# Gated linear attention on one core: the last unit's transpose, the scaling of the output weights, and the scores of keys and queries

**Profile.** How to read it: one execution, slowest core, us unless ns; L and a number is a source line. 1 busy time by engine, 2 the same in 40 slices (tenths; PEclk the granted TensorE clock), 3 DMA queues, 4 the chain that set the end, 5 groups by cost and what they waited for, 6 DMA issues and landing times. The chain is left out here.

```text
span 4165.1 us, 85056 instructions
## 1 busy us (share of the span) xinstructions
PE 4072.7 (98%) x30264; PEld 3085.3 (74%) x30264; DVE 3052.9 (73%) x6678; ACT 2275.9 (55%) x5934; POOL 1534.7 (37%) x1702
## 2 busy tenths in 40 slices
PE   7999999999999999999999999989999999999998
PEld 5787787777777777777777777767777777777775
DVE  4555545555488888888888887778888788878885
ACT  1222222222267666666666666656666666666663
POOL 2222222222234433333434433344444344444435
PEclk8999999999999999999999999999999999999999
DMA  4001000010433333333333344334344334344333
GB/s 140 28 28 33 20 30 22 28 33 14 146 88 92 85 95 99 86 91 82 100 85 86 95 131 126 87 108 105 100 106 110 105 104 114 101 115 113 101 97 92
DMA packets 756039, 356.10 MB, mean 85 GB/s; under 512 B 464032, under 2 KB 687264, under 8 KB 755616
## 3 DMA queue, kind: packets, MB, share of 16 engines
q1 hardware_dynamic: 719520, 295.42, 26.8%
q10 hardware_dynamic: 36096, 55.24, 4.6%
HBM read 214.39 MB, written 136.08 MB: 84 GB/s over the span
## 5 line engine op out<-in xcount | busy, mean ns | idle before, releaser
L1071 PE MATMUL bank<-xtile,wt 128*128 128x259 f32 x4096 | 1057.4, 391 | 6.1 <-PEq L654 2.5
L1071 PEld LDWEIGHTS bank<-xtile,wt 128*128 128x128 f32 x4096 | 733.5, 191 | 129.7 <-issue 32.4
L1458 ACT ACTIVATE xyinv<-bank 128x512 f16<-128x512 f32 x768 | 441.1, 593 | 333.7 <-PE bank L1401 332.9
L1695 PE MATMUL bank<-wot,xnt 128*128 128x512 f32 x1024 | 535.5, 613 | 21.1 <-POOL wot L1684 10.9
L1075 PE MATMUL bank<-wt,xtile 128*128 128x512 f32 x1024 | 516.3, 608 | 0.0
L1101 DVE SCALAR_TENSOR_TENSOR vraw<-bank,taps,vraw 128x256 f32<-128x256 f32 x768 | 363.8, 478 | 51.8 <-ACT vraw L1094 36.1
L1434 DVE TENSOR_TENSOR wlev<-bank,mask 128x256 f16<-128x256 f32 x768 | 306.7, 413 | 117.8 <-PE bank L1401 116.2
L442 PE MATMUL bank<-hb,wt 128*128 128x128 f32 x2816 | 375.2, 277 | 11.8 <-POOL hb L412 6.4
L442 PEld LDWEIGHTS bank<-hb,wt 128*128 128x128 f32 x2816 | 349.1, 193 | 34.3 <-issue 21.5
L1376 POOL TENSOR_TENSOR kend<-ktok,gts 128x256 f32<-128x256 f32 x256 | 157.6, 636 | 567.5 <-issue 567.3
L1351 POOL TENSOR_TENSOR ltm<-ltm,mask 128x512 f32<-128x512 f32 x128 | 159.6, 1247 | 447.8 <-DVE ltm L1339 447.8
(11 more groups left out here) (184 smaller groups left out, 8746.4 us busy)
## 6 DMA issues: line engine op xcount, KB each, us to landing
v_scratch<-vraw SPq DMA_DIRECT2D x64, 512.0 KB, 3.2
vtok<-v_scratch SPq DMA_DIRECT2D x512, 64.0 KB, 2.0
x_scratch<-tq SPq DMA_DIRECT2D x512, 64.0 KB, 1.9
xnt<-x_scratch SPq DMA_DIRECT2D x512, 64.0 KB, 2.4
grows<-row_scratch ACTq DMA_DIRECT2D x126, 256.0 KB, 3.5
k_scratch<-kraw SPq DMA_DIRECT2D x32, 512.0 KB, 3.8
ktok<-k_scratch SPq DMA_DIRECT2D x256, 64.0 KB, 2.0
b_scratch<-kraw SPq DMA_DIRECT2D x256, 64.0 KB, 1.8
```

The source lines that it names most:

```text
L1071: j = pe.matmul(b_p[:, 0:WIN], wt[:, k, c:c + P], xtile[:, par, k, :], **st)
L1458: act.activation(dst, b_inv[p][:].rearrange("p (a h b s) -> p a h b s", a=2, h=HEADS, s=z), ACT.Copy).then_inc(s[f"xy_sb{p}"], 1)
L1695: i = pe.matmul(b_o[:], xnt[:, h], wot[:, h], start=(h == 0), stop=(h == GV - 1))
```

**Old kernel.**

- median of 3 runs: 4161.9 us (4154.44 to 4163.88)
- the profiled execution: 4166.92 us, span 4165.1 us
- mean granted TensorE clock: 0.993
- TensorE matmuls busy: 4072.7 us (98%), 30264 instructions
- VectorE busy: 3052.9 us (73%)
- ScalarE busy: 2275.9 us (55%)
- GpSimd busy: 1534.7 us (37%)

**Computes.**

```python
x = L0_attn_hidden_states                     # (4, 1024, 512) f32
xn = _layernorm(x)
s = attention(xn)                             # gated delta rule, below
g = silu(feed_forward(xn))                    # routed feed forward, 1408 wide
return x + s * g

# attention: 8 heads of keys and queries, 16 heads of values, all 128 wide
q, k, v, z = xn @ w_qkvz.T                    # q, k, v through a causal convolution of 4 taps and silu
def step(S, (qt, kt, vt, gt, bt)):            # S: one 128 x 128 state per value head
    S = S * exp(gt)
    delta = (vt - kt @ S) * bt
    S = S + outer(kt, delta)
    return S, (qt * scale) @ S
xf = o * silu(z)
xn = xf * rsqrt(mean(xf * xf) + eps) * norm_weight
s = xn @ w_out.T
```

**Modification.** Three parts. The last unit (of 128) no longer goes through the blocks and HBM: GpSimd writes its scaled result to `kend`, TensorE transposes the four heads into a bank (`pe_turn`, called ahead of the last four output products), and VectorE copies them to `xnt`; the last chunk's multiplication by the gate and addition of the input are done by VectorE. The scaling of `wot` moves from GpSimd to VectorE, the load of the second half's weights becomes a step of the plan that follows the last output product of the first half, and an output product waits for the four scaled tiles it is about to use rather than for all eight. The scores of a key head with itself and with its query head become one matmul with 256 columns in place of two with 128, for which keys and queries share a buffer.

```diff
-        qt, kt = sb("qt", [P, 2, GK, TILE]), sb("kt", [P, 2, GK, TILE])
+        kqt = sb("kqt", [P, 2, 2, GK, TILE])
+        kt, qt = kqt[:, :, 0], kqt[:, :, 1]
...
-                pe.matmul(b_a[:, j * P:(j + 1) * P], kt[:, tile % 2, h, t], kt[:, tile % 2, h, t], start=True, stop=True)
-                i = pe.matmul(b_a[:, (KPB + j) * P:(KPB + j + 1) * P], kt[:, tile % 2, h, t], qt[:, tile % 2, h, t], start=True, stop=True)
+                i = pe.matmul(b_a[:].rearrange("p (t h c) -> p t h c", t=2, h=KPB)[:, :, j], kt[:, tile % 2, h, t], kqt[:, tile % 2, :, h, t], start=True, stop=True)
...
+            if n == UNITS - 1:
+                pool.wait_ge(s["su_ps"], UNITS)
+                pool.tensor_tensor(kend[:].rearrange("p h (a x) -> p a h x", a=NBLK), tq[:, n % 2], rms[:].unsqueeze(1).unsqueeze(3).broadcast_to([P, NBLK, HEADS, BLK]), ALU.mult).then_inc(s["xn_sb"], 1)
+                return
...
+        def pe_turn(pe):
+
+            pe.wait_ge(s["xn_sb"], 3 * UNITS)
+            pe.wait_ge(s["s_sb"], UNITS)
+            for h in range(HEADS):
+                t = pe.transpose(b_s0[:, h * P:(h + 1) * P], kend[:, h], ident)
+            t.then_inc(s["kq_ps"], 1)
+
         def dve_turn(dve, n):
 
+            if n == UNITS - 1:
+                dve.wait_ge(s["kq_ps"], UNITS + 1)
+                dve.wait_ge(s["out_ps"], NB * (CHUNKS - 1))
+                dve.tensor_copy(xnt[:, unit_heads(NB - 1)], quad(b_s0)).then_inc(s["xt_sb"], 1)
+                return
...
-        def pool_weigh(pool, g, h):
-
-            pool.wait_ge(s["wo_in"], 16 * (g + 1))
-            pool.tensor_scalar(wot[:, h], wot[:, h], nw[:, 0:1], None, ALU.mult).then_inc(s["wsc"], 1)
+        def dve_weigh(dve, g, h):
+
+            dve.wait_ge(s["wo_in"], 16 * (g + 1))
+            dve.tensor_scalar(wot[:, h], wot[:, h], nw[:, 0:1], None, ALU.mult).then_inc(s["wsc"], 1)
 
         def pe_out(pe, c, h):
             m, last = divmod(h, HEADS)
-            if last == 0:
+            if last == 0 and c == CHUNKS - 1 and m == NB - 1:
+                pe_turn(pe)
+                pe.wait_ge(s["xt_sb"], UNITS)
+            elif last == 0:
                 pe.wait_ge(s[f"y_in{m}"], 16 * NBLK * (c + 1))
+            if last == 0 and c % HALF_CHUNKS == 0:
+                pe.wait_ge(s["wsc"], c // HALF_CHUNKS * GV + (m + 1) * HEADS)
             if h == 0:
                 if c:
                     pe.wait_ge(s["po_sb"], c)
-                if c % HALF_CHUNKS == 0:
-                    pe.wait_ge(s["wsc"], GV * (c // HALF_CHUNKS + 1))
...
+            if c == CHUNKS - 1:
+                dve.wait_ge(s["po_sb"], CHUNKS)
+                dve.tensor_tensor(yout, pout[:], grow, ALU.mult).then_inc(s["yo_sb"], 1)
+                dve.wait_ge(s["yo_sb"], 2 * HALF_CHUNKS - 1)
+                dve.tensor_tensor(yout, yout, xrow, ALU.add).then_inc(s["yo_sb"], 1)
...
-                if c == HALF_CHUNKS - 1:
-                    load_out(sp, 1)
...
-        lane("pool weigh", (("pool", "weigh", g, h) for g in range(GROUPS) for h in range(GV)))
+        lane("sp outw", (("sp", "wload", g) for g in range(1, GROUPS)))
+        lane("dve weigh", (("dve", "weigh", g, h) for g in range(GROUPS) for h in range(GV)))
...
-            if at == ("pool", "weigh"):
-                return [("sp", "store", HALF_CHUNKS - 1)] if n else []
+            if at == ("sp", "wload"):
+                return [("pe", "out", n * HALF_CHUNKS - 1, GV - 1)]
+            if at == ("dve", "weigh"):
+                return [("sp", "wload", n)]
...
-            ("pe", "queries"): 0.45, ("pe", "scores"): 0.94,
+            ("pe", "queries"): 0.45, ("pe", "scores"): 0.91,
...
-("pool", "weigh"): 1.2,
+("sp", "wload"): 6.9, ("dve", "weigh"): 0.50,
```

More of the change, by code:

```diff
@@ L1707, in dve_out @@
             dve.tensor_tensor(pout[:], b_o[:], prow[:], ALU.add).then_inc(s["po_sb"], 1)
+            if c == CHUNKS - 1:
[3 more added lines that the diff above has]
+                dve.tensor_tensor(yout, yout, xrow, ALU.add).then_inc(s["yo_sb"], 1)
         def pool_out(pool, c):
-            if c < HALF_CHUNKS:
+            if c < HALF_CHUNKS or c == CHUNKS - 1:
                 return
@@ L1765, in attention @@
         for kind in ("xstore", "xload"):
-            lane("sp " + kind, (("sp", kind, n) for n in units))
+            lane("sp " + kind, (("sp", kind, n) for n in units[:-1]))
         for kind in ("vstore", "vload"):
@@ L1862, in after @@
                 if engine == "pe":
-                    return ([("sp", "xload", NB * n + i[1] // HEADS)] if i[1] % HEADS == 0 else []) + ([("dve", "out", n - 1), ("pool", "weigh", n // HALF_CHUNKS, GV - 1)] if i[1] == 0 else [])
+                    return ([("sp", "xload", NB * n + i[1] // HEADS), ("dve", "turn", NB * n + i[1] // HEADS), ("dve", "weigh", n // HALF_CHUNKS, i[1] + HEADS - 1)] if i[1] % HEADS == 0 else []) + ([("dve", "out", n - 1)] if i[1] == 0 else [])
                 return {"dve": [("pe", "out", n, GV - 1), ("sp", "store", n - 1) if n < HALF_CHUNKS else ("sp", "rows", n)], "pool": [("dve", "out", n)]}[engine]
@@ L1904, in after @@
                 ("pool", "norm"): [("act", "norm", n)],
-                ("dve", "turn"): [("pool", "norm", n)],
+                ("dve", "turn"): [("pool", "norm", n)] + ([("pe", "out", CHUNKS - 2, GV - 1)] if n == UNITS - 1 else []),
                 ("sp", "xstore"): [("dve", "turn", n), ("sp", "xload", n - 2)],
@@ L1919, in attention @@
             ("dve", "recall"): 1.13, ("dve", "learn"): 1.13, ("dve", "answer"): 0.87, ("dve", "out"): 0.70, ("dve", "values"): 1.25, ("dve", "turn"): 0.71,
-            ("sp", "kstore"): 0.45, ("sp", "kload"): 3.7, ("sp", "bstore"): 1.85, ("sp", "bload"): 2.6, ("sp", "vstore"): 0.45, ("sp", "vload"): 3.9, ("sp", "xstore"): 1.85, ("sp", "xload"): 2.7, ("sp", "rates"): 0.45, ("sp", "rows"): 1.35, ("sp", "store"): 0.45, ("pool", "weigh"): 1.2,
+            ("sp", "kstore"): 0.45, ("sp", "kload"): 3.7, ("sp", "bstore"): 1.85, ("sp", "bload"): 2.6, ("sp", "vstore"): 0.45, ("sp", "vload"): 3.9, ("sp", "xstore"): 1.85, ("sp", "xload"): 2.7, ("sp", "rates"): 0.45, ("sp", "rows"): 1.35, ("sp", "store"): 0.45, ("sp", "wload"): 6.9, ("dve", "weigh"): 0.50,
             ("pool", "knorm"): 2.30, ("pool", "keys"): 1.22, ("pool", "qnorm"): 1.92, ("pool", "unit"): 1.16, ("pool", "low"): 1.16, ("pool", "kend"): 1.25,
@@ L1957, in _ @@
                         load_rates(sp, *i)
+                    elif kind == "wload":
+                        load_out(sp, *i)
                     elif kind == "rows":
@@ L2073, in _ @@
                         dve_turn(dve, *i)
+                    elif kind == "weigh":
+                        dve_weigh(dve, *i)
                     elif kind == "out":
@@ L2096, in _ @@
                         pool_rms(pool, *i)
-                    elif kind == "weigh":
-                        pool_weigh(pool, *i)
                     elif kind == "out":
```

**Estimate beforehand.** TensorE, busy for 98% of the span, was taken as the bound. Middle minus 9, end minus 4.5, scores minus 4 and start plus 6 summed to minus 11.5 us, so 4150.5 us, range 4138 to 4163 us.

**After the run.** Run time stayed within half a per cent, down by 0.32%.

| | before | changed |
|---|---|---|
| median | 4160.29 us (4154.44 to 4167.83, 13 runs) | 4148.1 us (4143.45 to 4152.14, 13 runs) |
| the profiled execution | 4166.92 us, span 4165.1 us | 4147.07 us, span 4145.3 us |
| TensorE matmuls busy | 4072.7 us, 30264 instructions | 4067.3 us, 29756 instructions |
| VectorE busy | 3052.9 us | 3055.7 us |
| GpSimd busy | 1534.7 us | 1511.6 us |

The ratio is 0.9968, with a 95% interval from 0.9961 to 0.9975; on 4160.3 us that is 13.3 us less (10.4 to 16.2), or 0.32% faster. So a distance inside a trace sizes a local effect, and only the ratios size the whole.

A forecast was written before the change was run, and what follows sets the result against it.

The forecast's parts named there:

- The middle: minus 9 us: Change of halves: VectorE's scaling and waiting for four tiles cut TensorE's 10.9 us idle time, minus 9 us.
- The expected rest of 2 us: Change of halves: 2 us of TensorE's wait for the scaling of the weights was expected to stay.
- The start: plus 6 us: Start: about five scaling steps go ahead of VectorE's first taps; TensorE idles 5 us and restarts slower, plus 6 us.
- The end: minus 4.5 us: Last four heads: transposes and a copy replace the HBM load, products run quicker, VectorE closes faster; together minus 4.5 us.
- The scores: minus 4 us: Scores: four matmuls of 256 columns replace eight of 128; only overhead goes, 0.03 us a unit times 128, minus 4 us.
- The plan: "some us either way": Whole kernel: the plan is laid anew, which can move the rest by some us either way.
- The feared other side: VectorE blocks chains at the middle load, start costs 9 us, order loses 8 us: 4170 us or above; slower had chance 0.09.

**Why the prediction was right, and which of its steps were not.**

The forecast was 4150.5 us (4161.9 less 11.5 is 4150.4), in 4138 to 4163 us, and faster; the kernel took 4148.1 us, 13.3 us less than before (10.4 to 16.2) against 11.5 us forecast. The sum came out, but one of its reasons was wrong and some of its terms weren't confirmed, so the nearness of the total is in part luck.

**Main cause.** The largest piece is the idle time of TensorE at the change of halves: 10.9 us of waiting for the second half's weights, and about 2 us more at a lower clock behind it (granted clock 0.60 over the next 5.64 us), are gone (TensorE busy 49.32 of 50 us there in place of 39.12). With nothing changed but the planning of that load and the planned duration of the scaling, and with the new order that this gives, the kernel took 4153.16 us, 8.3 us less (4.6 to 12.1). The two smaller pieces are the end and the scores: alone, in the old order, they gave 4.2 us (0.8 to 7.9) and 5.0 us (1.2 to 8.7). The start took part of it back, and the new order of the second half gave some more; both are below.

**The middle: minus 9 us, for VectorE's quick steps and the wait for four tiles only. The step that failed is this attribution.** VectorE is indeed quicker, 0.4 us from step to step in place of GpSimd's 1.57 us, but that was not needed. With only the load planned, GpSimd scaled all eight tiles in 14.5 us, the output product waited for all eight, and the wait was still gone, because the plan put 8 us of other work between the scaling and the first product. The old plan did not know of the load, which took 9.5 us, and counted 1.2 us a tile, so it placed the product, and GpSimd's other steps, where they had to wait. The expected rest of 2 us did not appear either. The whole part on the weights, alone, gave 2.1 us less (from 5.8 less to 1.7 more), so what VectorE adds beyond the plan has not been shown to be a gain.

**The start: plus 6 us. The mechanism was right, the local size too small, the effect on the end not settled.** Six scaling steps went ahead of VectorE's first taps, VectorE stood 6.88 us for the weights, and TensorE idled 5.64 us; about five steps and 5 us had been forecast. The fifth eviction (ScalarE's reading of a finished bank) came 8.2 us later than with the scaling put behind the taps, since TensorE also ran its next product at 1.2 GHz, the lower of its two clock levels, after the pause (granted clock 0.50 over the 3.86 us from its start to its eviction, and 0.85 over the 34 us from 1096 us in place of 0.95 before). The Trainium skill (Perfetto Trace Analysis, Tensor Engine Instruction (MATMUL, LD_WEIGHTS)) says that ScalarE, VectorE and GpSimd take their instructions strictly in order; the trace agrees, as the taps' input had been ready since 1101.0 us and they began at 1108.04 us, behind six scaling steps. The prediction then counted the loss in full. With the scaling moved behind, and the same order on TensorE, the kernel took 4145.19 us, 2.9 us less by medians and 5 us by ratios, with overlapping intervals: neither the forecast 6 us nor a much smaller effect is excluded. Two other kernels, both without the wait in the middle, point to the forecast size: the one that scales on VectorE took 4159.84 us and the one that scales on GpSimd 4153.16 us, but their orders differ too.

**The end: minus 4.5 us.** In the old order the new end gave 4.2 us (0.8 to 7.9) and shortened the way from GpSimd's last multiplication to the end from 19.5 to 14.55 us. In the changed kernel that way is 9.85 us. What was missed: the transposes had been forecast behind the previous four heads' products, as in the old order; the new order runs these from 4129.18 us, before the multiplication ends at 4135.45 us. What the shorter way adds to the time was not measured by itself.

**The scores: minus 4 us.** 0.89 us a unit became 0.86 us, 3.8 us in all, and 5.0 us (1.2 to 8.7) were measured. The columns stay, and the instructions are spaced by them: 111 ns for 128 columns (0.89 us for eight) and 215 ns for 256 (0.86 us for four), so that joining two saves about 8 ns. The Trainium skill (TensorE: Matmul & The Clock Gate, LDWEIGHTS (loading the stationary operand)) gives a weight load's time as the columns divided by 1.2, in ns, 107 ns for 128. The trace's 111 ns for a pair of load and product is near that, but with half of the loads gone the unit's scores still took 0.86 us, so the load isn't shown to set the pace.

**The plan: "some us either way".** Changing one planned duration by 0.03 us, with the same instructions, made the kernel 5.8 us faster (2.1 to 9.6). That is no smaller than what the new end or the scores gave alone. 3.4 us of it are a shorter pause in the middle (7.47 us in place of 10.88), so it isn't all chance. The three parts alone add up to 11.3 us (2.1, 5.0 and 4.2) beside 13.3 us for the whole, but the first of these carries a new order of its own. One piece of order can be named: from 2810 to 4100 us TensorE idled 10.0 us in the changed kernel in place of 13.7, and with nothing but the one planned duration changed it idled 10.0 us too. How much of the 13.3 us is order in all stays open. The feared other side, VectorE holding up the chains at the second load, did not come: it stood 0.79 us there.

**What to carry to other kernels.**

In a kernel whose order is planned ahead, a wait of the bottleneck engine may be a wrong duration in the plan rather than a slow engine: put the transfer and measured durations into the plan first. Here that alone took the wait away, and the kernel was 8.3 us faster, the new order included. A step with no predecessor in the plan goes to the head of an idle engine's queue, and if its real input is a transfer it blocks that engine; give it its transfer as a predecessor. Here VectorE stood 6.88 us for the load that the plan didn't know, and 0.79 us for the one that it did. Before crediting a gain of a few tenths of a per cent to a part, measure what a mere change of order does: here 5.8 us (2.1 to 9.6).

**What the runs showed of the hardware.**

A pause of TensorE costs more than its length. Behind the 10.9 us pause before the change, two output instructions took 2.05 us where they take 1.02 to 1.10 us elsewhere, and the granted clock was 0.60 over 5.64 us; after the 5.64 us pause at the start of the changed kernel's attention stage it was 0.50 over the 3.86 us to the first eviction. Each comes to about 2 us lost (0.40 of 5.64 us, 0.50 of 3.86 us). At the end of the kernel before, too, the last eight output instructions took 5.40 us behind a pause of 3.56 us (granted clock 0.69), and 3.70 us in the changed kernel behind one of 0.78 us. The granted clock also differs between executions with the same instructions in the same order: from 1096 to 1130 us it was 0.95 in the kernel before and 1.00 with only the end changed, and the first output product came 133.1 and 130.2 us after TensorE's first product of the stage.
